# Sparse attention: weighted values summed on VectorE ahead of five output products, and a longer lead between the stages

### Which function is being tuned?

```python
q = (x @ Wq.T + bq).reshape(Bx, Lx, H, dh)
k = (x @ Wk.T + bk).reshape(Bx, Lx, H, dh)
v = (x @ Wv.T + bv).reshape(Bx, Lx, H, dh)
raw = jnp.einsum('blhd,bmhd->bhlm', q, k)
scores = jnp.where(mask, raw, 0.0) / scale
attn = jax.nn.softmax(scores, axis=-1)
out = jnp.einsum('bhlm,bmhd->blhd', attn, v).reshape(Bx, Lx, Dx)
return out @ Wo.T + bo
...
x = _layernorm(x + _L0_attn_ref(x, ...), axis=-1)
```

### What does the change do?

VectorE adds the weighted values of offsets 4 to 7 onto those of offsets 0 to 3 in one addition over 128x1024, and the term of the other keys onto offset 8; TensorE then makes five products with Wo instead of ten. The zero score of the other keys becomes a tenth column of the scores, written once, so that one maximum and one subtraction cover it. Scores and deviations run three sequences ahead of the residual (two before), the projection four (three before), the division stays two ahead. The products of the first two sequences are shared between GpSimd (offsets 0 to 3) and VectorE (the other five); before, those of the first alone, with five on GpSimd. The first load brings two sequences. The order of the stages in each engine's list changes.

```diff
-FIRST_ON_POOL = 5
+FIRST_ON_POOL = 4
...
-        score = ps_score[:, 0:TILES * NO * H].rearrange("p (t o h) -> p t o h", t=TILES, o=NO)
+        score = ps_score[:, 0:TILES * NW * H].rearrange("p (t o h) -> p t o h", t=TILES, o=NW)
...
-                             (xt[:, 0:L], d_x[:, 0:L])):
+                             (xt[:, 0:2 * L], d_x[:, 0:2 * L])):
...
-            pipelined(pool, [(ln_scale, 0), (products, 3), (early_low_weights, 0)])
+            pipelined(pool, [(ln_scale, 0), (products, 4), (early_low_weights, 0)])
...
-            pipelined(act, [(evacuate, 3), (exps, 2), (shared_early, 0), (for_router, 0), (to_features, 0), (w_high, 2)])
+            pipelined(act, [(evacuate, 4), (shared_early, 0), (w_high, 2), (for_router, 0), (to_features, 0), (exps, 3)])
...
+            dve.memset(score[:, :, NO, :], 0.0).then_inc(zero_score, 1)
...
+            def first_products(b):
+                dve.wait_ge(qk_out, b + 1)
+                dve.wait_ge(score_ready, b)
+                for i in range(FIRST_ON_POOL, NO):
+                    last = dve.tensor_tensor(prod[:, i, OFFSETS[i]:], qt[:, OFFSETS[i]:], kt[:, 0:L - OFFSETS[i]], ALU.mult)
+                last.then_inc(first_prod, 1)
...
-                dve.tensor_reduce(rowmax[:, :, :], sv, AX.X, ALU.max).then_inc(max_raw, 1)
-                dve.wait_ge(max_raw, b + 1)
-
-                dve.tensor_scalar(rowmax[:, :, :], rowmax[:, :, :], 0.0, None, ALU.max).then_inc(max_ready, 1)
+                dve.tensor_reduce(rowmax[:, :, :], sv, AX.X, ALU.max).then_inc(max_ready, 1)
                 dve.wait_ge(max_ready, b + 1)
-                dve.tensor_scalar(dev[:, :, NO, :], rowmax[:, :, :], -1.0, None, ALU.mult)
-                dve.tensor_tensor(dev[:, :, 0:NO, :], score,
-                                  rowmax[:, :, None, :].to_broadcast([P, TILES, NO, H]),
+                dve.tensor_tensor(dev[:, :, :, :], score,
+                                  rowmax[:, :, None, :].to_broadcast([P, TILES, NW, H]),
                                   ALU.subtract).then_inc(dev_ready, 1)
...
+            def sum_near(b):
+                dve.wait_ge(y_ready, 5 * b + 4)
+                dve.tensor_tensor(yt[:, 0:4, :], yt[:, 0:4, :], yt[:, 4:8, :], ALU.add).then_inc(y_summed, 1)
+
+            def weigh_far(b):
+                s = OFFSETS[8]
+                far, rest = (ps_cast[0][:, side * L:(side + 1) * L] for side in range(2))
+                dve.wait_ge(cast_ready, 5 * b + 5)
+                dve.tensor_tensor(yt[:, 8, s:], far[:, s:], vt[:, bass.ds(b * L, L - s)], ALU.mult).then_inc(y_far, 1)
+                dve.wait_ge(y_far, b + 1)
+                dve.scalar_tensor_tensor(yt[:, 9, :], rest, vsum[:, bass.ds(b, 1)], yt[:, 8, :],
+                                         ALU.mult, ALU.add).then_inc(y_ready, 1)
...
-            pipelined(dve, [(bind(weigh, (0, 1)), 1), (normalise, 0), (deviations, 2), (bind(weigh, (2,)), 1),
-                            (divide_weights, 2), (bind(weigh, (3, 4)), 1), (w_low, 2), (logits, 0), (residual, 1)])
+            pipelined(dve, [(residual, 0), (bind(weigh, (0, 1)), 1), (only_at(lambda: first_products(1), 1), 3), (divide_weights, 2), (moments, 0),
+                            (bind(weigh, (2,)), 1), (bind(weigh, (3,)), 1), (sum_near, 1), (scale_rows, 0),
+                            (weigh_far, 1), (deviations, 3), (w_low, 2), (logits, 0)])
...
-            def output(b, i):
-                if i == 0:
-                    pe.wait_ge(z_ready, b)
-                pe.wait_ge(y_ready, 5 * b + i + 1)
-                for o in (2 * i, 2 * i + 1):
-                    last = pe.matmul(ps_o[:, 0:L], wa[:, 3, :], yt[:, o, :], start=(o == 0), stop=(o == NW - 1))
-                if o == NW - 1:
-                    last.then_inc(o_ready, 1)
+            def output(b):
+                pe.wait_ge(z_ready, b)
+                pe.wait_ge(y_summed, b + 1)
+                for o in range(4):
+                    pe.matmul(ps_o[:, 0:L], wa[:, 3, :], yt[:, o, :], start=(o == 0), stop=False)
+                pe.wait_ge(y_ready, 5 * b + 5)
+                pe.matmul(ps_o[:, 0:L], wa[:, 3, :], yt[:, 9, :], start=False, stop=True).then_inc(o_ready, 1)
...
-            pipelined(pe, [(bind(cast, 0), 1), (bind(cast, 1), 1), (bind(scores, 0), 2), (turn_sum, 0), (shared_early, 0),
-                           (project, 3), (bind(scores, 1), 2), (bind(output, 0), 1), (bind(cast, 2), 1),
-                           (bind(output, 1), 1), (bind(cast, 3), 1), (turn_rows, 0), (bind(output, 2), 1),
-                           (bind(cast, 4), 1), (turn_weights, 2), (bind(output, 3), 1), (router, 0),
-                           (bind(output, 4), 1)])
+            pipelined(pe, [(bind(cast, 0), 1), (bind(cast, 1), 1), (project, 4), (turn_sum, 0), (shared_early, 0),
+                           (bind(scores, 0), 3), (bind(cast, 2), 1), (bind(cast, 3), 1), (bind(scores, 1), 3),
+                           (turn_weights, 2), (bind(cast, 4), 1), (turn_rows, 0), (output, 1), (router, 0)])
```

More of the change, by code:

```diff
@@ L335, in build @@
         prod_ready, rstd_ready = sems("prod_ready rstd_ready")
-        (max_raw, max_ready, dev_ready, den_part, den_ready, rden_ready, wn_ready, wlo_ready, y_ready,
+        zero_score, y_summed, y_far = sems("zero_score y_summed y_far")
+        (max_ready, dev_ready, den_part, den_ready, rden_ready, wn_ready, wlo_ready, y_ready,
          z_ready, stat_ready, mv_ready, var_ready, xn_ready, logit_ready) = sems(
-            "max_raw max_ready dev_ready den_part den_ready rden_ready wn_ready wlo_ready y_ready "
+            "max_ready dev_ready den_part den_ready rden_ready wn_ready wlo_ready y_ready "
             "z_ready stat_ready mv_ready var_ready xn_ready logit_ready")
@@ L395, in _ @@
                     (digits[:, :], d_const[:, C["digits"][0]:C["digits"][1]]), (b2_raw[:, :], d_b2),
-                    (xt[:, L:], d_x[:, L:])):
+                    (xt[:, 2 * L:], d_x[:, 2 * L:])):
                 sp.dma_start(dst, src).then_inc(loaded, 16)
@@ L455, in products @@
                 for i, off in enumerate(OFFSETS):
-                    if i < FIRST_ON_POOL or not (isinstance(b, int) and b == 0):
+                    if i < FIRST_ON_POOL or not (isinstance(b, int) and b <= 1):
                         last = pool.tensor_tensor(prod[:, i, off:], qt[:, off:], kt[:, 0:L - off], ALU.mult)
                 last.then_inc(prod_ready, 1)
-                if isinstance(b, int) and b == 0:
+                if isinstance(b, int) and b == 1:
                     for name, dst, top_row in later:
@@ L583, in evacuate @@
                 act.wait_ge(prod_ready, b)
-                if isinstance(b, int) and b == 1:
-                    act.wait_ge(first_prod, 1)
+                if isinstance(b, int) and b in (1, 2):
+                    act.wait_ge(first_prod, b)
                 act.activation(qt[:, :], ps_qk[:, 0:L], ACT.Identity, bias=cols[:, 0:1])
@@ L808, in _ @@
             dve.memset(ones[:, :], 1.0).then_inc(ones_set, 1)
+            dve.memset(score[:, :, NO, :], 0.0).then_inc(zero_score, 1)
             dve.memset(yt[:, :, :], 0.0).then_inc(setup, 1)
             dve.wait_ge(setup, 3)
[L811 to L814, removed]
+            def first_products(b):
[4 more added lines that the diff above has]
+                last.then_inc(first_prod, 1)
+            first_products(0)
             dve.wait_ge(loaded, 7 * 16)
@@ L823, in deviations @@
                 sv = score.rearrange("p t o h -> p t h o")
+                dve.wait_ge(zero_score, 1)
                 dve.wait_ge(score_ready, b + 1)
-                dve.tensor_reduce(rowmax[:, :, :], sv, AX.X, ALU.max).then_inc(max_raw, 1)
-                dve.wait_ge(max_raw, b + 1)
-                dve.tensor_scalar(rowmax[:, :, :], rowmax[:, :, :], 0.0, None, ALU.max).then_inc(max_ready, 1)
+                dve.tensor_reduce(rowmax[:, :, :], sv, AX.X, ALU.max).then_inc(max_ready, 1)
                 dve.wait_ge(max_ready, b + 1)
-                dve.tensor_scalar(dev[:, :, NO, :], rowmax[:, :, :], -1.0, None, ALU.mult)
-                dve.tensor_tensor(dev[:, :, 0:NO, :], score,
-                                  rowmax[:, :, None, :].to_broadcast([P, TILES, NO, H]),
+                dve.tensor_tensor(dev[:, :, :, :], score,
+                                  rowmax[:, :, None, :].to_broadcast([P, TILES, NW, H]),
                                   ALU.subtract).then_inc(dev_ready, 1)
@@ L864, in weigh @@
                         w = ps_cast[i % 2][:, (o % 2) * L:(o % 2 + 1) * L]
[L865 to L869, removed]
-                    last.then_inc(y_ready, 1)
+                        s = OFFSETS[o]
+                        last = dve.tensor_tensor(yt[:, o, s:], w[:, s:], vt[:, bass.ds(b * L, L - s)], ALU.mult)
+                    last.then_inc(y_ready, 1)
+            def sum_near(b):
[9 more added lines that the diff above has]
```

(15 more changed lines are left out.)

### Where does the old version spend its time?

How to read it: one execution, slowest core, us unless ns; L and a number is a source line. 1 busy time by engine, 2 the same in 40 slices (tenths; PEclk the granted TensorE clock), 3 DMA queues, 4 the chain that set the end, 5 groups by cost and what they waited for, 6 DMA issues and landing times.

```text
span 795.1 us, 14816 instructions
## 1 busy us (share of the span) xinstructions
PE 698.3 (88%) x5274; PEld 510.7 (64%) x5274; DVE 508.4 (64%) x1154; ACT 375.0 (47%) x607; POOL 240.7 (30%) x379
## 2 busy tenths in 40 slices
PE   8999999787999994788988878999989988889994
PEld 5688888565777773455655556556655655667773
DVE  2476776575678985657766362545445565769886
ACT  1212211533677672266676724444344534656662
POOL 6443531622000002256555403233341433100001
PEclk8999998999999998699999988999999998999998
DMA  8600000000000003200000000000000000000000
GB/s 311 220 1 1 0 0 1 0 2 0 1 1 0 1 1 131 81 2 2 0 0 1 1 1 2 1 2 1 0 0 0 1 1 2 1 0 14 7 13 21
DMA packets 6225, 16.44 MB, mean 21 GB/s; under 512 B 1360, under 2 KB 4256, under 8 KB 5024
## 3 DMA queue, kind: packets, MB, share of 16 engines
q1 hardware_dynamic: 4736, 7.98, 2.9%
q0 software_dynamic: 1440, 7.80, 2.8%
HBM read 14.80 MB, written 1.05 MB: 20 GB/s over the span
## 4 chain that ended last, share of the span: by engine, by line
issue 36%; PE 33%; DVE 19%; ACT 6%; POOL 4%; DVEq 0%; POOLq 0%; ACTq 0%; DMA 0%; SPq 0%
PE psum L1284 4%; PE psum L1593 3%; ACT probs L697 3%; PE psum L1687 2%; DVE head_max L1176 2%; PE psum L1320 2%; PE psum L1690 2%; POOL probs L535 2%; DVE reach L1004 1%; PE psum L1573 1%; PE psum L1554 1%; POOL rstd L468 1%; DVE sum_inv L1152 1%; DVE head_max L1175 1%; PE psum L1605 1%
## 5 line engine op out<-in xcount | busy, mean ns | idle before, releaser
L468 POOL TENSOR_TENSOR rstd<-var,half 128x2 f32<-128x2 f32 (+1 forms) x40 | 30.5, 763 | 333.0 <-DVE var L911 294.8
L535 POOL TENSOR_SCALAR_AFFINE_SELECT probs<-probs 128x512 f32<-128x512 f32 x128 | 82.4, 667 | 86.1 <-ACT probs L697 86.1
L697 ACT ACTIVATE probs<-psum 128x768 f32<-128x768 f32 x128 | 97.6, 812 | 13.6 <-PE psum L1578 11.6
L1059 DVE TENSOR_TENSOR h_gated<-h_act,psum 128x1024 f32<-128x1024 f32 x64 | 78.0, 1219 | 30.8 <-ACT h_act L661 20.5
L1066 DVE TENSOR_TENSOR h_lo<-h_gated,h_hi 128x1024 fp32r<-128x1024 f32 x64 | 78.0, 1219 | 1.0 <-ACT h_hi L670 0.9
L709 ACT ACTIVATE packs<-psum 128x512 fp32r<-128x512 f32 x64 | 37.4, 601 | 86.9 <-PE psum L1555 86.9
L670 ACT ACTIVATE h_hi<-h_gated 128x1024 fp32r<-128x1024 f32 x64 | 68.0, 1063 | 21.2 <-PE psum L1467 18.1
L1175 DVE TENSOR_REDUCE head_max<-psum 128x2 f32<-128x256 f32 x64 | 26.9, 421 | 63.2 <-PE psum L1690 63.2
L1465 PE MATMUL psum<-h_hi,down_hi 128*128 128x512 f32 x128 | 52.0, 406 | 4.6 <-DVE h_lo L1066 4.6
L457 POOL TENSOR_TENSOR prod<-qt,kt 128x256 f32<-128x256 f32 (+8 forms) x68 | 46.3, 716 | 24.2 <-PE psum L1284 13.9
L1448 PE MATMUL psum<-x_hi,up_hi 128*128 128x512 f32 x128 | 51.3, 401 | 0.0
(11 more groups left out here) (272 smaller groups left out, 1603.9 us busy)
## 6 DMA issues: line engine op xcount, KB each, us to landing
rep<-d_const POOLq DMA_DIRECT2D x1, 2048.0 KB, 12.7
up_hi<-d_w POOLq DMA_DIRECT2D x2, 1024.0 KB, 11.3
down_hi<-d_w POOLq DMA_DIRECT2D x2, 1024.0 KB, 13.3
w_up<-d_w SPq DMA_DIRECT2D x1, 1280.0 KB, 9.4
w_down<-d_w SPq DMA_DIRECT2D x1, 1280.0 KB, 13.3
w_up<-d_w SPq DMA_DIRECT2D x1, 1024.0 KB, 4.7
w_down<-d_w SPq DMA_DIRECT2D x1, 1024.0 KB, 6.7
d_out<-xn SPq DMA_DIRECT2D x8, 128.0 KB, 1.8
```

Source lines behind the costliest of these rows:

```text
L535: last = pool.affine_select(out=blocks, in_=blocks, compare_op=ALU.is_ge, fill=0.0, base=0, pattern=[[0, 4], [1, P]], channel_multiplier=-1)
L697: act.activation(probs[:, r % 2, 2 * pair:2 * pair + 2, :], psum[:, 2 + 2 * pair:4 + 2 * pair, 0:3 * P], ACT.Exp, scale=(LINE_SCALE, SCALE ...
L1059: dve.tensor_tensor(h_gated[:, u % 2, :, :], h_act[:, u % 2, :, :], bank[2 + u % 2][:, None, :].to_broadcast([P, HC, W]), ALU.mult).then_i ...
```

### How fast was the old version?

| | |
|---|---|
| median of 3 runs | 796.6 us (793.71 to 801.32) |
| profiled execution, its own time | 796.85 us |
| its span | 795.1 us |
| TensorE matmul busy | 698.3 us (88%) |
| VectorE busy | 508.4 us (64%) |
| ScalarE busy | 375.0 us (47%) |
| GpSimd busy | 240.7 us (30%) |

### What happened to the run time?

The kernel now needs 1.4% more time.

The changed kernel took 807.53 us (median of 4 runs, 803.08 to 810.77) beside 795.15 us for the kernel before: a ratio of 1.0144, 95% interval 1.0096 to 1.0193. It is slower by about 12 us, where 785.5 us, 11 less than the 796.6 known at that time, were forecast. The profiled execution took 803.08 us, the shortest of the four, with a span of 801.0 us against 795.1; the mean granted clock of TensorE over the span fell from 0.946 to 0.914.

What follows compares the result with a forecast made beforehand. TensorE was taken to bound the steady sparse attention, with VectorE nearly equal after the change. 796.6 - 13 (shorter sequences) + 2 (longer lead) = 785.6, so 785.5 us was predicted, 778 to 793 in 8 of 10 cases.

Steps and rivals of the forecast that it cites:

- the clock was taken as given: Steady sparse attention: TensorE at clock 1.00 sets 14.67 us a sequence; five fewer output products take off 2.6 us.
- The lost gain: Steady sparse attention: 12.8 us a sequence expected, 1.9 us gained over about seven steps, 13 us in all.
- The cost of the longer lead: Start and end of the sparse attention: a further filling step and last steps without scores to fill TensorE, 2 us.
- The way to the other side that was named: VectorE's and TensorE's queues wait for each other, 3 us a sequence, kernel about 802 us; slower by over 1%: 0.07.

### Why was the prediction wrong?

The kernel came out at 807.5 us against 795 before, and 785.5 us was forecast.

**What failed: the clock was taken as given.** The forecast read TensorE's clock of 1.00 in the steady part and took 2.6 us of output products off each sequence, "TensorE would then need about 12.1 us", with 12.8 us expected. That the removed work was itself what kept the clock up was not considered. This is the main cause of the miss: from 41 to 128 us the mean granted clock fell from 0.96 to 0.76, so that 0.24 x 87 = 21 us of TensorE's full rate were lost there (3.5 us before), about what five products in eight sequences would have saved (8 x 2.6 = 21). Six steps of the attention took 14.4 us each, in both traces of the changed kernel, where the forecast had 12.8; the kernel before took 14.85. That is 9.4 us of the 22 by which the forecast was off. The proof has two sides. With ten output products put back and the addition left out, in the new order, the clock stood at 1.00 from 60 to 100 us, where the changed kernel had 0.82 and 0.67, and the six steps took 82.7 us instead of 86.2. With ten useless products a sequence added, the changed kernel became faster, 802.1 us instead of 807.5 to 808.6, while the same useless products made the kernel before slower, 802.8 us instead of 796.1.

The lost gain alone does not make the kernel slower than before, for its six steps are still 2.9 us shorter. The time lost against the kernel before lies in three other places, told below: in the trace near the median the last step cost 5.1 us, the start 2.7 and the stages behind 6.5. With the ten products back the kernel took 811.0 us, no less than the changed kernel, since its trace (an execution of 804.1 us) lost 7.7 us in the start and 4.9 in the stages behind; what its median has beyond that trace is not shown.

**What was right: the work at full clock.** With ten useless products added and the clock at 1.00 throughout, one sequence took 12.6 us including 1.1 us of these products, below the 12.8 that were forecast without them. Ten products in the new order took 13.6 us a sequence, 1.1 less than before. TensorE was busy 20.00 of 20 us in both; VectorE did not become the limit.

**The cost of the longer lead: sized at 2 us.** The last step alone lost 5.1 us (14.4 instead of 9.3). Of this about 3.4 us came from an encounter that the forecast did not see: the new addition has both inputs in SBUF and meets GpSimd's subtraction over 128x2048, and takes 5.09 us instead of 1.22. With the subtraction in sixteen pieces the addition took 1.32 us, the step 11.0 us and the kernel 802.8 us instead of 808.6.

The start is the other part of this term. In the six traces with the new order the first sum of attention and input came at 41.9, 46.6, 46.7, 49.5, 51.7 and 53.8 us, with a mean clock from 18 to 50 us of 0.87, 0.89, 0.79, 0.74, 0.68 and 0.66; in the two with the old order it came at 43.6 and 44.0 us, with 0.95 and 0.93. In the trace of the changed kernel near its median this is 2.7 us later than before. Which part of the change lowers the clock there (the longer lead, or the products on constants that the change moved) no run has isolated.

**The way to the other side that was named**, mutual waits of the two in-order queues at 15.1 us a sequence and 802 us, has nearly the right time and the wrong reason: TensorE was busy 20.00 of 20 us, only slowly, and more work for it made the kernel faster.

**What was left out: the stages behind.** They run the same instructions, yet took 650.2 to 651.8 us in all six traces with the changed attention and 645.0 and 645.3 us in both with the old one. At the change from the second attention to its successor the same instructions run, here in the chain of waits of the kernel before and of the changed one (16 products with the probabilities, then the first scores, of which the second chain lists three of four):

```profile
457.61 0.79 PE psum L1605 x16
458.39 0.43 PE psum L1687 x4
```

```profile
458.28 1.40 PE psum L1621 x16
459.68 0.72 PE psum L1703 x3
```

In four of the six traces, both of the changed kernel among them, the clock fell at 308.4 or 308.5 us behind the end of the first attention and stayed at half for 13.6 or 13.7 us. In the old surroundings it was still up there, and fell at 313.0 us in one trace and 322.5 us in the other. From 300 to 350 us behind that end it stood at half for 27.3 us in all in these four traces, and for 13.7 in the two old ones; at half rate the difference of 13.6 us is worth 6.8 us where TensorE is the limit. At 300 us the instructions of ScalarE start 0.5 to 0.7 us later than in the trace of before, at 350 us 6.3 to 6.5 us later. So the loss of these four lies there, where the clock is low. With the projection moved between the two halves of the scores the clock stood at half for 30.7 us of the same stretch, and 6.4 us were lost in it; with the ten products it stood at half for 13.7 us there, and the loss lies elsewhere. Why the fall comes so regularly at this place with the changed attention no run has isolated, and it stays open.

### What carries over to other kernels?

Before taking work from an engine whose clock follows its load, ask what else in that stretch keeps it loaded: products that seem to cost only their own time may be holding up the speed of all the others, and a share of busy time of 100% does not show it, the granted clock does. A quick test is to add useless products (here ten of 128x256 a sequence), with the same edit in the kernel before as a control: if only the changed kernel gets faster, the clock was the price. Compare two traces part by part, too: here the steady part held its ground, and the start, the end and stages that nobody edited lost the time. And when an operand moves from PSUM to SBUF on VectorE, look at what GpSimd runs beside it, and keep GpSimd's operations short there.

### What did the runs show of the hardware?

TensorE's clock fell to half inside stretches where the engine was busy without a gap: the falls at 76.0, 93.1 and 106.7 us of the changed kernel lie in the second 18 score instructions of a sequence, which have 16 moving columns behind a load of 128x128; the one at 65.8 us lies at the start of the output products, behind both halves of the scores. A VectorE addition over 128x1024 in SBUF took 1.22 us alone, 5.09 us beside one GpSimd subtraction of 4.50 us, and 1.32 us beside the subtraction in pieces. Ten bf16 products of 128x256 on constants (1.11 us) per sequence lowered the changed kernel's time by 5.4 to 6.5 us and raised that of the kernel before by 6.7 us.
